# A selective scan whose product with B leaves PSUM and is scanned in place in the state buffer

### What does this kernel compute?

```python
xdbl = jnp.einsum('bld,kd->blk', z, W_xproj)
dt_in, Bm, Cm = jnp.split(xdbl, [DT_RANK, DT_RANK + D_STATE], axis=-1)
dt = jax.nn.softplus(jnp.einsum('blr,dr->bld', dt_in, W_dt) + b_dt)
A_bar = jnp.exp(dt[..., None] * A)
Bx = (dt * z)[..., None] * Bm[:, :, None, :]
# h[t] = A_bar[t] * h[t-1] + Bx[t], along the 128 tokens
_, h = jax.lax.associative_scan(comb, (A_bar, Bx), axis=1)
y = jnp.einsum('blds,bls->bld', h, Cm) + D_skip * z
```

### What was edited?

The product with B is written to the state buffer of its pair instead of back to PSUM, and the scan reads it there and overwrites it in place. A new semaphore, `s_prod`, is raised by the product, and the next use of the PSUM banks waits for it instead of for the scan (`s_scan`). The wait for GpSimd's reading of the state buffer (`s_hc`) moves from in front of the scan to in front of the product. To free a semaphore, `s_xd` and `s_bc` are joined in one, `s_low`, with the counts adapted at the four places that wait for it.

```diff
             def scan_pair(k):

                 c, b = k // PAIRS, U_BANK[k % 2]
-                bx = ps[:, b:b + 2, :]
+                bx = hid[k % 3]
                 if k % PAIRS == 0:
-                    ve.wait_ge(s_bc, 2 * c + 1)
+                    ve.wait_ge(s_low, 3 * c + 2)
                 ve.wait_ge(s_uf, k + 1)
-                ve.tensor_tensor(bx, bx, Bt[c % 2].rearrange("p (a t) -> p a t", a=1).broadcast_to((P, 2, CN)), ALU.mult)
-                ve.drain()
-                ve.wait_ge(s_dec, 2 * k + 2)
                 if k >= 3:
                     ve.wait_ge(s_hc, k - 2)
-                ve.tensor_tensor_scan(hid[k % 3], dec[k % 3], bx.rearrange("p x t -> p (x t)"), 0.0, ALU.mult, ALU.add)\
+                ve.tensor_tensor(bx.rearrange("p (x t) -> p x t", x=2), ps[:, b:b + 2, :],
+                                 Bt[c % 2].rearrange("p (a t) -> p a t", a=1).broadcast_to((P, 2, CN)), ALU.mult).then_inc(s_prod, 1)
+                ve.drain()
+                ve.wait_ge(s_dec, 2 * k + 2)
+                ve.tensor_tensor_scan(bx, dec[k % 3], bx, 0.0, ALU.mult, ALU.add)\
                   .then_inc(s_scan, 1)
...
             def spread_u(k):
...
                 if k >= 2:
-                    pe.wait_ge(s_scan, k - 1)
+                    pe.wait_ge(s_prod, k - 1)
```

More of the change, by code:

```diff
@@ L215, in tower @@
         s_wfree = {b: sem(f"s_wfree{b}") for b in (4, 5, 7)}
-        s_hn, s_xT, s_sig, s_z, s_xd, s_bc = [sem(n) for n in ("s_hn", "s_xT", "s_sig", "s_z", "s_xd", "s_bc")]
+        s_hn, s_xT, s_sig, s_z, s_low, s_prod = [sem(n) for n in ("s_hn", "s_xT", "s_sig", "s_z", "s_low", "s_prod")]
         s_sp, s_dt, s_u = sem("s_sp"), sem("s_dt"), sem("s_u")
@@ L572, in weigh_hidden @@
                 if k % PAIRS == 0:
-                    pool.wait_ge(s_bc, 2 * c + 2)
+                    pool.wait_ge(s_low, 3 * c + 3)
                 pool.wait_ge(s_scan, k + 1)
@@ L741, in enter_low @@
                 act.activation(xd, ps[:, b, :], ACT.Copy).then_inc(s_wfree[b], 1)
-                act.drain().then_inc(s_xd, 1)
+                act.drain().then_inc(s_low, 1)
             def enter_steps(c, g):
@@ L762, in enter_bc @@
                 act.activation((Bt, Ct)[x][c % 2], ps[:, b, :], ACT.Copy).then_inc(s_wfree[b], 1)
-                act.drain().then_inc(s_bc, 1)
+                act.drain().then_inc(s_low, 1)
             def leave_scale(c):
@@ L1094, in enter_steps @@
             def enter_steps(c, g):
-                pe.wait_ge(s_xd, c + 1)
+                pe.wait_ge(s_low, 3 * c + 1)
                 b = seat("edt", c, g)
@@ L1787, in scan_pair @@
                 c, b = k // PAIRS, U_BANK[k % 2]
-                bx = ps[:, b:b + 2, :]
+                bx = hid[k % 3]
                 if k % PAIRS == 0:
-                    ve.wait_ge(s_bc, 2 * c + 1)
+                    ve.wait_ge(s_low, 3 * c + 2)
                 ve.wait_ge(s_uf, k + 1)
-                ve.tensor_tensor(bx, bx, Bt[c % 2].rearrange("p (a t) -> p a t", a=1).broadcast_to((P, 2, CN)), ALU.mult)
+                if k >= 3:
+                    ve.wait_ge(s_hc, k - 2)
+                ve.tensor_tensor(bx.rearrange("p (x t) -> p x t", x=2), ps[:, b:b + 2, :],
+                                 Bt[c % 2].rearrange("p (a t) -> p a t", a=1).broadcast_to((P, 2, CN)), ALU.mult).then_inc(s_prod, 1)
                 ve.drain()
                 ve.wait_ge(s_dec, 2 * k + 2)
-                if k >= 3:
-                    ve.wait_ge(s_hc, k - 2)
-                ve.tensor_tensor_scan(hid[k % 3], dec[k % 3], bx.rearrange("p x t -> p (x t)"), 0.0, ALU.mult, ALU.add)\
+                ve.tensor_tensor_scan(bx, dec[k % 3], bx, 0.0, ALU.mult, ALU.add)\
                   .then_inc(s_scan, 1)
```

### What does the profiler show before the change?

One profiled execution on the slowest core, in us unless ns is written; L12 is line 12 of the kernel. 1 busy time (PEld: TensorE's weight loads), 2 busy tenths in 40 slices (PEclk: granted clock), 3 DMA queues, 4 the chain that ended last, 5 costly groups with the idle time before them and its releaser, 6 DMA issues.

```text
span 1636.1 us, 21680 instructions
## 1 busy us (share of the span) xinstructions
PE 1340.6 (82%) x6312; PEld 848.0 (52%) x6313; DVE 777.7 (48%) x1503; ACT 556.5 (34%) x943; POOL 536.2 (33%) x564
## 2 busy tenths in 40 slices
PE   0548799999899873699898487899999889999992
PEld 0223343353353463699798274574665745555551
DVE  1376589677687753111111644635446342333333
ACT  0355367766755310132222131513416011222220
POOL 5358789667675561011111000000000160112120
PEclk9969899899899885699999657788897889999996
DMA  6155165444443114799985200000000133545423
GB/s 134 19 135 129 46 176 129 121 110 109 124 123 94 40 59 122 220 281 267 251 256 172 77 1 1 1 0 0 0 1 0 75 113 117 175 138 161 152 79 128
DMA packets 69700, 177.33 MB, mean 108 GB/s; under 512 B 9952, under 2 KB 34272, under 8 KB 69440
## 3 DMA queue, kind: packets, MB, share of 16 engines
q1 hardware_dynamic: 41216, 137.01, 29.9%
q10 hardware_dynamic: 19584, 21.33, 5.0%
q0 software_dynamic: 8832, 18.17, 3.8%
HBM read 154.16 MB, written 22.31 MB: 108 GB/s over the span
## 4 chain that ended last, share of the span: by engine, by line
PE 59%; DVE 10%; issue 8%; POOL 7%; POOLq 5%; ACT 3%; DMA 3%; DVEq 2%; ACTq 1%; SPq 1%
PE ps L1043 33%; PE ps L1375 3%; PE ps L1475 3%; PE ps L1174 3%; PE ps L1357 3%; DVE arena L1797 3%; PE ps L1354 2%; PE ps L1355 2%; POOL ew_in L577 2%; PE ps L1188 2%; POOL ew_out L577 2%; PE ps L1365 1%; PE ps L1204 1%; DMA arena<-sorted 1%; PE ps L1467 1%
## 5 line engine op out<-in xcount | busy, mean ns | idle before, releaser
L1797 DVE TENSOR_TENSOR_SCAN arena<-arena,ps 128x1024 f32<-128x1024 f32 x96 | 219.5, 2287 | 39.0 <-ACT arena L834 14.6
L677 POOL DMA_INDIRECT token<-arena,ids_i x88 | 84.6, 961 | 425.2 <-DVEq L1956 213.1
L1043 PE MATMUL ps<-xTF,wreg 96*128 96x512 f32 x352 | 199.3, 712 | 8.2 <-DVE arena L2002 4.4
L1174 PE MATMUL ps<-arena,pick 32*128 32x512 f32 x384 | 115.6, 690 | 48.7 <-DVE arena L1797 36.8
L531 POOL TENSOR_SCALAR x_all<-row_f 128x4 f32<-128x4 f32 (+2 forms) x5 | 1.2, 243 | 435.4 <-DVEq L1717 435.4
L1043 PE MATMUL ps<-xT,wreg 96*128 96x512 f32 (+3 forms) x296 | 132.9, 597 | 7.5 <-DVEq L2017 5.4
L577 POOL TENSOR_TENSOR ew_in<-arena 128x1024 f32<-128x1024 f32 x48 | 112.6, 2352 | 68.6 <-PE ps L1188 41.2
L1792 DVE TENSOR_TENSOR ps<-ps,arena 128x1024 f32<-128x1024 f32 x96 | 116.7, 1216 | 38.2 <-PE ps L1174 36.9
L1043 PEld LDWEIGHTS ps<-xTF,wreg 96*128 96x128 f32 x352 | 73.9, 224 | 99.8 <-issue 88.7
L577 POOL TENSOR_TENSOR ew_out<-arena 128x1024 f32<-128x1024 f32 x48 | 112.5, 2352 | 28.8 <-PE ps L1188 15.0
L834 ACT ACTIVATE arena<-arena,wreg 128x508 f32<-128x508 f32 x128 | 84.5, 710 | 57.9 <-DVE arena L1797 32.1
(11 more groups left out here) (264 smaller groups left out, 2357.9 us busy)
## 6 DMA issues: line engine op xcount, KB each, us to landing
arena<-dt SPq DMA_DIRECT2D x64, 512.0 KB, 4.8
ew_in<-dt SPq DMA_DIRECT2D x32, 512.0 KB, 4.6
arena<-in_e_all SPq DMA_DIRECT2D x16, 896.0 KB, 5.4
ew_out<-in_e_out SPq DMA_DIRECT2D x20, 675.0 KB, 8.0
arena<-in_e_out SPq DMA_DIRECT2D x20, 675.0 KB, 8.0
arena<-in_e_low ACTq DMA_DIRECT2D x48, 256.0 KB, 2.6
ew_in<-in_e_in SPq DMA_DIRECT2D x20, 576.0 KB, 7.6
arena<-in_e_in SPq DMA_DIRECT2D x20, 576.0 KB, 7.3
```

The lines of the kernel that those rows point to most:

```text
L677: pool.indirect_dma_start(token_rows[m], bass.IndirectOffsetOnAxis(ids_i[k][:, 0:1], 0), yb[k], None)\
L1043: last = pe.matmul(o, lhs, rhs, start=(n == 0), stop=(n == len(pairs) - 1))
L1174: last = pe.matmul(ps[:, U_BANK[k % 2] + x, :], pick[r, K_U + i * P:K_U + (i + 1) * P], uT[c % 2][r, g, :], start=True, stop=True)
L1797: ve.tensor_tensor_scan(hid[k % 3], dec[k % 3], bx.rearrange("p x t -> p (x t)"), 0.0, ALU.mult, ALU.add)\
```

### How fast was the old version?

| | |
|---|---|
| time, median of three runs | 1625.37 us (1618.12 to 1627.64) |
| profiled execution | 1638.02 us, its span 1636.1 us |
| the first and last scan start at | 100.9 and 568.0 us of the span |
| busy over the span | TensorE 82%, VectorE 48%, ScalarE 34%, GpSimd 33% |

### What happened to the run time?

Change in run time: +7.2%.

The change made the kernel slower: 1742.96 us (median of 4 runs, 1731.11 to 1747.75) against 1626.51 us of the kernel before (median of 4 runs), a ratio of 1.0724 with a 95% interval of 1.068 to 1.0768. The profiled execution took 1743.32 us, its span 1741.5 us.

What follows compares the result with a forecast made beforehand. TensorE's work, fillers included, was taken to set the pace late in the scan, with gaps early. From 1625 us, 12 for earlier bank release came off and 2 for the GpSimd wait went on: about 1615 us, range 1598 to 1631.

Steps and rivals of the forecast that it cites:

- The product and the scan take as long as before: VectorE's two operations per pair, from about 100 to 570 us: product 1.216 us and scan 2.287 us, taken as unchanged.
- Late in the scan TensorE's work sets the pace: Late in the stretch TensorE is busy 49 of 50 us, so PSUM pairs that come free earlier bring nothing.
- The earlier release of the PSUM banks: Spreading matmuls for pair k wait for product k-2, not its scan: about 12 of 36.8 us of waits saved.
- The wait for GpSimd, moved from the scan to the product: The product waits until GpSimd has read the state buffer of three pairs back: about 1 to 5 us added.
- The strongest case for a loss: GpSimd just in time: one pair in four pays the product, 29 us, about 1652 us; over 1% slower: 0.09.

### Why was the prediction wrong?

The forecast was about 1615 us, a small gain, with a range from 1598 to 1631; the kernel took 1743 us.

**The main cause of the loss** is where the scan's second input lies. Before, it read its decays from SBUF and the product from PSUM; with the product in the state buffer both inputs come from SBUF, and then VectorE's scan and GpSimd's operations no longer run at the same time: whichever starts first runs to its end, and the other is held. One operand shows it: with TensorE waiting for the scan again before it fills the PSUM banks, and all else of the change kept, the kernel took 1748.4 us; with the scan's second input moved back to PSUM on top of that, and nothing else changed, it took 1629.4 us, against 1622.4 us of the kernel before, measured with them. That operand alone took the mean scan from 2930 to 2287 ns and GpSimd's product with C, in the half of its calls that write to `ew_in`, from 3204 to 2355 ns.

**How it adds up.** In the kernel before, from 99 to 571 us, GpSimd was busy for 339.3 us and the scans for 219.5 us; they overlapped, and no scan took over 2.29 us. One after the other they need 558.8 us, an estimate from these two sums, more than the 472 us of the stretch. After the change the scans ran from 99.4 to about 678 us, some 579 us, and in 526 of these at least one of the two was at work, so the two together set the pace for most of it. The product, which must wait until GpSimd has read the buffer, waited 87.8 us for it, and TensorE behind it got slots later, not earlier.

**Step by step.**

- *The product and the scan take as long as before.* This is the step that failed. The product did (1206 ns against 1216). The scan did not: 2949 ns on average against 2287, between 2290 and 4437. The prediction took the scan's time over from the kernel before and put the move of its operand from PSUM to SBUF at nothing, without a reason; the length of GpSimd's product, 2352 ns, was not in the sum at all, and it went to about 3010 ns ((153.3 + 135.9) us over 96).
- *Late in the scan TensorE's work sets the pace.* This was so in the kernel before (49 of 50 us busy from 450 to 500 us), and no longer after: over the whole scan TensorE was then busy for 462 of 580 us, and GpSimd for 511.
- *The earlier release of the PSUM banks, by the product and not by the scan, is worth about 12 us, a third of the 36.8 us that TensorE waited for it.* The mechanism is real, but in the changed kernel its worth cannot be told from nothing: with the release by the scan 1748.4 us, a ratio of 1.0760 (1.0703 to 1.0818), with the release by the product 1743.0 us, a ratio of 1.0724 (1.068 to 1.0768). A gain shows with GpSimd's product cut to 64 of 1024 columns in both: there the changed kernel took 1602.5 us with the release by the product and 1624.7 us with the release by the scan, and of the 27.2 us taken from TensorE's wait 22 us, more than a third, came off the time. What the release would give with GpSimd's product whole and the two engines not holding each other was not tried: a bank that is released by the product can't be what the scan reads.
- *The wait for GpSimd, moved from the scan to the product, costs 1 to 5 us.* It was of that size where the engines did not hold each other: with that wait moved and the product written to SBUF, but the scan reading PSUM and releasing the banks, the kernel was at 1.0039 of the one before (1.0005 to 1.0073), about 6 us, with 1 to 12 us in the interval.
- *The strongest case for a loss: in one pair of four the product waits behind GpSimd, 24 x 1.22 = 29 us, about 1652 us.* (Added to 1625 us that is 1654.) It named the right engine, and the product did come to wait for it. But it took GpSimd's operations as long as before; where they were, in the run with the scan's input back in PSUM, the same wait came to 14.6 us only, and in the changed kernel it was 87.8 us.

The Trainium skill, in "SBUF — State Buffer", section "Who interferes with whom", states that a VectorE instruction with two SBUF inputs contends with a GpSimd instruction that reads SBUF; its section "SBUF: two separate sides" adds that the one that starts first has the shared pair of ports for the whole instruction, while the other is fully blocked. The trace of the changed kernel agrees: at 328.97 us a scan started, GpSimd's operation of 329.02 us was recorded at 4.39 us instead of 2.35, and ended 2.15 us behind the scan.

**A consequence, not the first cause:** the granted TensorE clock over the scan stretch fell from 0.90 to 0.83, and TensorE's busy time there rose from 424 to 462 us for about the same matmuls; in the run with the scan's input back in PSUM the mean clock of the whole execution was 0.877 again, against 0.878 before and 0.856 after. How much of the loss the lower clock carries was not measured by itself.

### What carries over to other kernels?

Before an operand of VectorE is moved from PSUM to SBUF, count its inputs in SBUF: if the move makes it two of two, add up that instruction's time and GpSimd's time over the stretch. Here 219.5 + 339.3 us against a stretch of 472 us give an estimate of 87 us of loss, made after the result; the stretch grew by 108.5 us from first to last scan. The row of the instruction itself, its size and its waits, said nothing. If an engine that the diff doesn't touch shows longer operations of the same size (2352 to 3010 ns), look for what it shares with the one that was changed. The trace of the kernel before already held a sign: a small 128x64 operation of VectorE with both inputs in SBUF took 2.33 us beside GpSimd's product with C and 0.22 us, at the same size, when GpSimd was quiet.

### What did the runs show that was not expected?

- The time that an instruction is held counts as its own length in the profile: scans of 2290 to 4437 ns, while the idle time before them fell from 39.0 to 25.4 us. "Busy" rose by 172 us on GpSimd and by 64 us in the scan, with no work added.
- GpSimd's small operations are held like its large ones: its 128x4 products at line 480 averaged 665 ns after the change and 199 ns before.
- With GpSimd mostly quiet, a scan in place with both inputs in SBUF takes 2293 ns in the median; with one input in PSUM it takes 2287 ns. So the operand's place cost next to nothing here where GpSimd was not in the way.
